# Extra TensorE products in the waits around the border of two passes and in the first batch's attentions

### What is the reference?

```
for i in range(8):                                   # first layer
    w = 1 - exp(-abs(rho_i) * 0.1)
    outs.append(abs(ifft(qfft * (1 - w) + xfft * w)) + x)
o = stack(outs, axis=2)
o = (o - mean(o, (0, 1, 2))) * rsqrt(var(o, (0, 1, 2)) + 1e-5) * gamma + beta
attn = softmax(einsum('bl,bckl->bck', q, o))
tokens = einsum('bck,bckl->bcl', attn, o)
...                                                  # second layer, 16 heads of 16
q, k, v = split(film(rmsnorm(tokens)) @ qkv_w.T + qkv_b)
tokens = tokens + masked_attn(rope(q), rope(k), v) @ out_w.T + out_b
update = masked_attn(rmsnorm(tokens) @ wq.T, rmsnorm(seq) @ wk.T, rmsnorm(seq) @ wv.T) @ mha_out_w.T
tokens = tokens + sigmoid(concat([tokens, update]) @ gate_w.T) * update
g, val = split(rmsnorm(tokens) @ gu_w.T)
out = tokens + (silu(g) * val) @ down_w.T
```

### Which lines change?

Small products are added at places where TensorE is about to wait. At the border they multiply the identity by itself into bank 0, which is not read any more in that pass: four ahead of the wait for the sums, eight ahead of the wait for scale and shift, and eight at the end of the block. In the second pass they multiply a 128x128 part of `w_out` by 256 of its columns: into bank 0 ahead of the first batch's waits outside the attentions, into bank 7 in the gaps of the attentions of that batch (`tail` or `rest` false). Nothing reads them. In the cross attention the first filler after a second pair follows a wait for `v_ok`, since bank 7 is in use until then. Batches from the second on run as before.

```diff
+                def keep_clock(k):
+                    for _ in range(k):
+                        nc.tensor.matmul(ps[0][:, 0:P], eye[:], eye[:], start=True, stop=True)
+
+                keep_clock(4)
                 pe.wait_ge(both_ok, 1)
...
                 m.then_inc(mom_ps, 1)
+                keep_clock(8)
                 pe.wait_ge(bn_ok, 2)
...
                 m.then_inc(bn_ps, 1)
+                keep_clock(8)
...
             def _(pe):
+                def keep_clock(bank, k):
+                    for _ in range(k):
+                        nc.tensor.matmul(ps[bank][:, 0:L], w_out[:, 0, 0:P], w_out[:, 0, :], start=True, stop=True)
...
                     def fill(where, g=None):                      # of self_attention
+                        if not tail:
+                            keep_clock(FILL, {"first banks": 0, "maxima": 4, "turned": 1, "first values": 0,
+                                              "first pair": 0 if g else 1, "second pair": 2, "last values": 1}[where])
...
                     turn(4, O, OT_ps)                             # between_attentions
+                    if not tail:
+                        keep_clock(0, 1)
                     pe.wait_ge(kv_ok, at(n, 2, 2))
...
                         project(OUT_BANKS[tt], 0, tt, OT, w_out, 0, L).then_inc(att_ps, 1)
+                    if not tail:
+                        keep_clock(0, 1)
...
                     turn(5, tok1, tok1T_ps, ready=(tok1_ok, n))
+                    if not tail:
+                        keep_clock(0, 1)
                     pe.wait_ge(srcT_ok, n + 2)
...
+                    if not tail:
+                        keep_clock(0, 4)
                     pe.wait_ge(X1_ok, n + 2)
...
                     def fill(where, g=None):                      # of cross_attention
+                        if not rest and where in ("turned", "second pair", "last values") and (where, g) != ("turned", 0):
+                            if (where, g) == ("second pair", 0):
+                                pe.wait_ge(v_ok, n + 1)
+                            keep_clock(FILL, 2 if where == "second pair" else 1)
...
                 turn(SRC_BANK, src, srcT_ps)                      # start of the second pass
+                keep_clock(0, 6)
                 pe.wait_ge(srcT_ok, 1)
                 pe.wait_ge(fold_ok, 1)
                 for tt in range(NT):
                     keys_and_values(0, tt, range(4)).then_inc(kv_ps, 1)
+                keep_clock(0, 12)
                 pe.wait_ge(X1_ok, 1)
                 turn(X_BANK, X, X1T_ps)
+                keep_clock(0, 2)
                 pe.wait_ge(X1T_ok, 1)
...
                 v_.then_inc(qkv_ps, 1)
+                keep_clock(0, 4)
                 self_attention(0, tail=False, rest=False)
```

### Where does the old version spend its time?

How to read it: one execution, slowest core, us unless ns; L and a number is a source line. 1 busy time by engine, 2 the same in 40 slices (tenths; PEclk the granted TensorE clock), 3 DMA queues, 4 the chain that set the end, 5 groups by cost and what they waited for, 6 DMA issues and landing times.

```text
span 1679.2 us, 33877 instructions
## 1 busy us (share of the span) xinstructions
PE 1568.1 (93%) x12110; PEld 1097.8 (65%) x12110; DVE 1186.5 (71%) x2855; ACT 853.5 (51%) x1596; POOL 263.6 (16%) x460
## 2 busy tenths in 40 slices
PE   6899995779999999999999999999999999999988
PEld 5666663445666666666666666666667666666666
DVE  2499997566777676767676767676767676767653
ACT  3488885234545454545454545454545454545452
POOL 4266663010101010101010101010101010101010
PEclk9999997678999999999999999999999999999999
DMA  6344444010010101010001010101010101010100
GB/s 194 124 175 175 175 178 175 5 60 26 32 36 32 34 31 34 31 34 31 34 31 34 31 34 31 36 29 42 24 47 19 47 19 47 19 47 18 52 8 13
DMA packets 39712, 94.33 MB, mean 56 GB/s; under 512 B 4928, under 2 KB 20704, under 8 KB 39424
## 3 DMA queue, kind: packets, MB, share of 16 engines
q1 hardware_dynamic: 36496, 85.95, 14.5%
q0 software_dynamic: 2176, 7.22, 1.2%
q10 hardware_dynamic: 1008, 0.73, 0.1%
HBM read 56.14 MB, written 37.75 MB: 56 GB/s over the span
## 4 chain that ended last, share of the span: by engine, by line
issue 65%; PE 8%; POOL 5%; DVE 3%; ACT 1%; POOLq 0%; ACTq 0%; DVEq 0%
PE bank L1236 3%; PE bank L1311 1%; POOL tok2b L965 1%; PE bank L1216 1%; POOL tok0b L937 1%; POOL rstd L953 1%; PE bank L1291 1%; ACT Pt L1039 1%; DVE dead L1595 0%; DVE QX L1685 0%; DVE QS L1685 0%; PE bank L1330 0%; PE bank L1209 0%; PE bank L1259 0%; POOL mse L930 0%
## 5 line engine op out<-in xcount | busy, mean ns | idle before, releaser
L1039 ACT ACTIVATE Pt<-bank 128x1024 f32<-128x1024 f32 x256 | 262.0, 1024 | 235.8 <-PE bank L1236 235.8
L1236 PE MATMUL bank<-QKT 32*128 32x256 f32 x2048 | 297.1, 408 | 24.0 <-ACT QKT L1032 3.8
L1231 PE MATMUL bank<-QKT 32*128 32x256 f32 x2048 | 274.6, 406 | 2.5 <-ACT QKT L1027 2.5
L1236 PEld LDWEIGHTS bank<-QKT 32*128 32x128 f32 x2048 | 178.8, 188 | 146.9 <-ACT Pt L1039 68.6
L1311 PE MATMUL bank<-X3T,w_gu 128*128 128x256 f32 x1024 | 251.5, 385 | 0.7 <-ACT X3T L1092 0.7
L1311 PEld LDWEIGHTS bank<-X3T,w_gu 128*128 128x128 f32 x1024 | 186.6, 192 | 28.4 <-DVE VP L1661 4.6
L1685 DVE TENSOR_REDUCE QS<-bank 128x4 f32<-128x1024 f32 x128 | 155.3, 1224 | 60.8 <-PE bank L1231 59.2
L1685 DVE TENSOR_REDUCE QX<-bank 128x4 f32<-128x1024 f32 x128 | 153.9, 1222 | 47.6 <-PE bank L1231 46.8
L1231 PEld LDWEIGHTS bank<-QKT 32*128 32x128 f32 x2048 | 167.7, 187 | 17.2 <-issue 10.6
L1032 ACT ACTIVATE QKT<-bank 128x256 f32<-128x256 f32 x128 | 49.1, 383 | 239.4 <-PE bank L1259 239.4
L953 POOL TENSOR_TENSOR rstd<-mse,mhalf 128x1 f32<-128x1 f32 x32 | 18.9, 605 | 910.7 <-DVE mse L1748 910.7
(11 more groups left out here) (273 smaller groups left out, 2720.4 us busy)
## 6 DMA issues: line engine op xcount, KB each, us to landing
o<-stored SPq DMA_DIRECT2D x68, 512.0 KB, 3.2
stored<-o SPq DMA_DIRECT2D x64, 512.0 KB, 2.6
src<-in_fside SPq DMA_DIRECT2D x17, 256.0 KB, 2.7
X<-in_x SPq DMA_DIRECT2D x16, 256.0 KB, 6.2
out_dram<-res SPq DMA_DIRECT2D x15, 256.0 KB, 2.2
qrow<-in_cond SPq DMA_DIRECT2D x17, 128.0 KB, 3.3
w_gu<-in_gu_wT POOLq DMA_DIRECT2D x1, 2048.0 KB, 12.0
w_down<-in_down_wT POOLq DMA_DIRECT2D x1, 1024.0 KB, 14.3
```

The costliest lines, as they stand in the source:

```text
L1039: nc.scalar.activation(Pt[:, g % 2, 2 * pair:2 * pair + 2].rearrange("p j t c -> p (j t c)"), psum[:, 4 * 512:6 * 512], ACT.Exp).then_inc( ...
L1231: return nc.tensor.matmul(ps[j][:, qt * C:(qt + 1) * C], QKT[j * HP:(j + 1) * HP, g, qt * P:(qt + 1) * P], QKT[j * HP:(j + 1) * HP, g, C:2 ...
L1236: return nc.tensor.matmul(ps[4 + j % 2][:, kt * C:(kt + 1) * C], QKT[j * HP:(j + 1) * HP, g, C + kt * P:C + (kt + 1) * P], QKT[j * HP:(j + ...
```

### What were the times without the change?

| | |
|---|---|
| time, median of 3 | 1675.87 us (1675.62 to 1677.03) |
| the profiled execution | 1681.31 us, span 1679.2 us, mean granted clock 0.975 |
| TensorE busy | 1568.1 us, 93% |
| VectorE busy | 1186.5 us, 71% |
| ScalarE busy | 853.5 us, 51% |
| TensorE's clock in 40 slices, in tenths | 9999997678999999999999999999999999999999 |

### What did the forecast say?

It took TensorE's low granted clock to bound the first attentions from 293 us on, VectorE's scores and weighted sums before that; gains of some 18.5 us less 3.5 us gave 1661 us, range 1654 to 1669 us.

### Faster or slower?

Run time went down by 0.91%.

The kernel with the change took 1662.32 us (1661.12 to 1664.13, 4 runs), beside 1676.45 us (1675.62 to 1677.52, 4 runs) for the kernel before: 14.1 us less between the medians. The recorded ratio is 0.9909, with a 95% interval of 0.9887 to 0.9931 (the quotient of the two medians is 0.9916). The predicted time was 1661 us.

The account below looks back on a forecast made before the run.

Parts of the forecast that it names:

- The three group periods: First batch's self attention: three periods shrink from 22.9 us to three of 5.69 us, a gain of 5.8 us.
- the last group: Last group of the first batch's self attention, at full clock: a gain of about 3.3 us.
- the output part: Output part after the first batch's self attention, at full clock: a gain of 2.3 us.
- the end of the cross attention: End of the first batch's cross attention, at full clock: a gain of about 3 us.
- Before the first turn of maxima: Transposes, start of two projections, head transposes and first scores, up to the first maxima: a gain of 3.9 us.
- The border: Between the first and second pass: a gain of about 0.5 us.
- The discount: 3.5 us taken off the sum for fillers overrunning a gap and places where VectorE's own list becomes the limit.
- The way to a slower time: Fillers do not hold the clock and overrun their gaps, about 1684 us; chance of slower 0.07.
- the twelve ahead of the first transposes of X: Fillers at the second pass's start: 5.8 us at full clock, ahead of the wait that ends at 293.47 us.

### Why was the prediction right?

The main cause is TensorE's clock. In the kernel before it was granted 0.50 to 0.84 of full speed in every 10 us stretch from 270 to 360 us, and 0.70 and 0.79 from 380 to 400 us, in TensorE's waits of the first batch; the same products then took 1.94 us instead of 1.07 us. With the fillers it was 1.00 in every stretch from 290 to 440 us, and the stretch from the first transposes of X to the second batch's first turn of maxima shrank from 107.1 to 89.0 us. Three kernels, run beside a kernel before of 1679.53 us, show that it is the clock. With the same fillers cut to two columns the clock fell to 0.50 at 340 us, and the kernel took 1682.36 us. With only the attentions' fillers it was full from 310 us on, and the kernel took 1666.64 us. With only those of the border and the start it was 0.50 at 310 to 320 us, and the kernel took 1675.47 us.

The Trainium skill, in "TensorE: Matmul & The Clock Gate", Part 1: The HAM clock gate, says that the array has two levels, 1.2 GHz as the throttled default and 2.4 GHz released by activity. The trace agrees: eight products of 256 columns took 3.75 us at a granted clock of 0.50 and 1.97 us at 1.00.

**The terms of the sum were right where they went by the same work at full clock.** The three group periods were put at 5.8 us and gave 5.87; the last group at 3.3 and gave 3.07; the output part at 2.3 and gave 2.24; the end of the cross attention at 3 and gave 3.58. The group periods need no model: the kernel before ran a group of its cross attention in 5.69 us where its clock was full, and the kernel after ran each of the three in the self attention in that time.

**Before the first turn of maxima 3.9 us were forecast, and 3.3 came.** The transposes of X gained their 0.5 us, but the projections still started at 295.66 us (295.69 before). They now wait for VectorE to write out keys and values, which stands behind X in its list; a faster TensorE had uncovered the next wait.

**The border was forecast at 0.5 us and gave nothing.** The spread of scale and shift took 1.16 us instead of 2.07, and VectorE's copy started 0.78 us earlier. But the engines meet at the end of the block, and there VectorE waited 1.48 us for TensorE's last eight fillers, after 0.49 us before. X was transposed no earlier, at 293.67 us after 293.47 us.

**The discount is the term that was mis-sized, and that helped the number.** The prediction took 3.5 us off its sum, for fillers that overrun a gap and for VectorE's list. Its terms add up to 18.8 us (it says some 18.5), and in the trace all that lies before the second batch's first turn of maxima gave 17.9 us. So the sum was 0.9 us too high, not 3.5; the one overrun that could be measured, in the last group of the self attention, is 8.61 us with fillers against 8.24 us without at full clock. Another 0.8 us of the 18.7 us between the spans came from the end of the kernel, outside the sum.

That the medians are only 14.1 us apart, and 13.4 us in a second comparison, has another reason: the profile that the sum was read from was a long execution. It took 1681.31 us, 4.9 us above its kernel's median of 1676.45 us, while the profiled execution of the changed kernel, at 1662.56 us, was within 0.3 us of its own. A second profile of the kernel before, at 1677.87 us, had value products at full clock where the first had them at half, and took 3.1 us less from the first turn of maxima to the second batch's; in 25 executions the kernel took from 1673.59 us, at a mean clock of 0.981, to 1682.61 us, at 0.974. The discount should have been taken from there: 1681.31 us beside a median of 1675.87 us stood on the page before the prediction, and 18.8 less these 5.4 us would have been 13.4 us (an estimate in hindsight). So the cause and the terms were right by reasoning, and that 1661 us came so near is in part luck: a discount taken for one reason stood in for another.

**The way to a slower time did not come.** The prediction named one: that the fillers do not hold the clock, take almost 1 us each at half of it, and overrun their gaps, to about 1684 us. The fillers held the clock from 290 us on, and the twelve ahead of the first transposes of X took 5.34 us, under half a microsecond each. The danger was real in part: the six fillers before those ran at a granted clock of 0.62, and with the first pass's fillers taken out, in an execution whose source load came late as well, the twelve ended with no slack. There X was transposed 22.24 us after the spread of scale and shift, 1.4 us more than with the whole change. Whether the missing fillers or the load made that is not settled; what the first pass's fillers are worth stays open.

### What carries over to other kernels?

Read the granted clock beside the busy share, stretch by stretch; where it is low in a stretch on the chain, price it by the same instructions at full clock elsewhere in the same trace. Here fillers paid where each fitted its wait at full clock, and every run of gaps needed its own: a clock that was raised before the attention was lost in it again. Where the clock goes up and down, one profile is one draw: compare the profiled execution's time with the median before taking its stretches as typical, and find where two profiles differ before putting the difference down to an edit.

### What was not expected of the hardware?

- The clock can fall while the page shows TensorE busy. With two-column fillers TensorE was busy 8.75 us of 10 at 340 us, at a granted clock of 0.50; with the wide ones 9.09 us, at 1.00. The busy share does not tell the clock.
- The kernel before varied by 9.0 us over 25 executions, with its mean granted clock; the kernel with the change, at a mean clock of 0.993 to 0.996, varied by 2.4 us over five and 3.0 us over four.
- The Trainium skill, in "TensorE: Matmul & The Clock Gate", Part 1: The HAM clock gate, says that the point at which the clock changes differs from run to run. The two profiles of the kernel before agree, with 1.93 us and 1.07 us for the same value products.
- The clock also falls in the last batch, where the change has no fillers, and not in every execution: from the first to the fourth turn of maxima of its cross attention five of the eight profiles took 17.13 or 17.14 us, the others 18.52, 19.92 and 20.00 us, at a granted clock of 0.91, 0.83 and 0.83.
- Two columns took hardly less time than 128: sixteen two-column records at the border took 1.93 us at full clock, and sixteen of 128 columns in the same place 2.03 us. At a granted clock of 0.53 sixteen two-column records took 3.26 us.
